# Octonion feed-forward: gate/up tables read as 128 adjacent columns, down table laid by tile

### What is the reference?

```python
def ternary_dequant(W):
    scale = jnp.mean(jnp.abs(W))
    Wq = scale * jnp.clip(jnp.round(W / scale), -1.0, 1.0)
    return W + jax.lax.stop_gradient(Wq - W)

def oct_ternary_linear(xp, W):
    Wq = ternary_dequant(W)
    M = jnp.einsum('jik,jod->koid', S_OCT, Wq)      # S_OCT: 8x8x8, entries 0, 1, -1
    return jnp.einsum('...id,koid->...ko', xp, M)

xp = x.reshape(B, T, 8, 64)
gate = oct_ternary_linear(xp, w_gate).reshape(B, T, -1)   # 8 components of 170
up = oct_ternary_linear(xp, w_up).reshape(B, T, -1)
h = jax.nn.silu(gate) * up
out = oct_ternary_linear(h.reshape(B, T, 8, 170), w_down).reshape(B, T, 512)
```

### Which lines change?

Tile m of the gate/up stage becomes the 128 adjacent columns 128m to 128m+127 of GU; GU itself is laid as before. Hidden value 128m+p now stands in row p of tile m, so DN has to be laid to match: its DRAM table is read as rows (component and hidden value) of 64 floats, and a transfer lays those rows of one component that fall in one tile. A component spans two or three tiles, which gives 18 pieces for each of 8 output components: 144 transfers of up to 128 rows of 256 bytes, where there were 64 of 16 rows of 2,816 bytes. The table transfers are spread evenly over 19 weight loads, where they stood behind the first 16.

```diff
-        dn_table = nc.dram_tensor("dn_table", (2, P, OM * OD), F32, kind="Internal").ap()
+        dn_table = nc.dram_tensor("dn_table", (2, OCT * OHP, OD), F32, kind="Internal").ap()
...
+        def hidden_rows():
+
+            out = []
+            for m in range(OM):
+                for i in range(OCT):
+                    lo, hi = max(OHP * i - P * m, 0), min(OHP * (i + 1) - P * m, P)
+                    if lo < hi:
+                        out.append((m, i, lo, hi))
+            return out
...
-                sync.dma_start(dn_table[s], t[:, 2, :]).then_inc(table_out, 16)
+                sync.dma_start(dn_table[s].rearrange("(p m) d -> p (m d)", m=OM), t[:, 2, :]).then_inc(table_out, 16)
...
-            todo = [(i, k) for i in range(OCT) for k in range(OCT)]
+            blocks = [(i, k) for i in range(OCT) for k in range(OCT)]
+            rows = [(m, i, lo, hi, k) for m, i, lo, hi in hidden_rows() for k in range(OCT)]
+            loads = STREAM - IN_BLOCKS - 2
             for n in range(IN_BLOCKS + 2, STREAM):
                 load_w(n)
-                for i, k in todo[:4]:
+                g = n - IN_BLOCKS - 2
+                for i, k in blocks[len(blocks) * g // loads:len(blocks) * (g + 1) // loads]:
                     s, j = int(sign[i][k] < 0), i ^ k
                     sync.dma_start(f(GU[64 * (i % 2):64 * (i % 2) + 64, :, i // 2, OHP * k:OHP * (k + 1)]),
                                    gu_table[s, 64 * (j // 4):64 * (j // 4) + 64, j % 4]).then_inc(gu_in, 16)
-                    sync.dma_start(f(DN[OR * i:OR * i + OR, k, :, :].rearrange("p m d -> p (m d)")),
-                                   dn_table[s, OR * j:OR * j + OR, :].rearrange("p (m d) -> p m d", d=OD)
-                                   ).then_inc(dn_in, 16)
-                todo = todo[4:]
-            assert not todo
+                for m, i, lo, hi, k in rows[len(rows) * g // loads:len(rows) * (g + 1) // loads]:
+                    s, j = int(sign[i][k] < 0), i ^ k
+                    row = OHP * (j - i) + P * m
+                    sync.dma_start(f(DN[lo:hi, k, m, :]), dn_table[s, row + lo:row + hi, :]).then_inc(dn_in, 16)
...
-                    w = GU[:, g, t, m::OM]
+                    w = GU[:, g, t, tile(m)]
...
-            pe.wait_ge(dn_in, 16 * OCT * OCT)
+            pe.wait_ge(dn_in, 16 * OCT * len(hidden_rows()))
```

### Where does the old version spend its time?

How to read it: one execution, slowest core, us unless ns; L and a number is a source line. 1 busy time by engine, 2 the same in 40 slices (tenths; PEclk the granted TensorE clock), 3 DMA queues, 4 the chain that set the end, 5 groups by cost and what they waited for, 6 DMA issues and landing times.

```text
span 523.5 us, 5968 instructions
## 1 busy us (share of the span) xinstructions
PE 509.4 (97%) x2229; PEld 421.4 (80%) x2229; DVE 222.7 (43%) x356; ACT 156.3 (30%) x251; POOL 182.1 (35%) x178
## 2 busy tenths in 40 slices
PE   8999989998999999999999999999999999999995
PEld 7878766665688888888888888887899999999884
DVE  3778995889751111111111343433953211122443
ACT  5558745233222122121212243222113333222000
POOL 4426698679423031121303123111312223332110
PEclk9999999999999999999999999999999999999999
DMA  8220152000016441513325051100000000000111
GB/s 296 111 81 14 68 167 80 1 0 2 0 44 177 108 135 28 163 55 108 99 64 153 22 152 41 52 28 1 1 0 1 0 0 1 0 1 1 50 51 60
DMA packets 20949, 31.61 MB, mean 60 GB/s; under 512 B 3008, under 2 KB 13248, under 8 KB 20928
## 3 DMA queue, kind: packets, MB, share of 16 engines
q1 hardware_dynamic: 20928, 31.33, 19.3%
HBM read 27.06 MB, written 4.26 MB: 60 GB/s over the span
## 4 chain that ended last, share of the span: by engine, by line
PE 82%; DVE 6%; issue 4%; POOL 4%; ACT 2%; DMA 1%; SPq 0%; POOLq 0%; DVEq 0%; ACTq 0%
PE ps L758 18%; PE ps L756 18%; PE ps L757 18%; PE ps L1030 9%; PE ps L1031 9%; PE ps L1062 3%; PE ps L1060 3%; DVE xn L1076 1%; POOL RH L408 1%; DMA xr<-x_rows 1%; DVE yg L1230 1%; PE ps L764 1%; POOL RL L410 1%; DVE AL L1303 1%; DVE S L1217 1%
## 5 line engine op out<-in xcount | busy, mean ns | idle before, releaser
L756 PE MATMUL ps<-AH,WH 128*128 128x512 f32 (+1 forms) x320 | 123.7, 387 | 0.5 <-DVE AL L286 0.5
L758 PE MATMUL ps<-AH,WL 128*128 128x512 f32 (+1 forms) x320 | 123.8, 387 | 0.0
L757 PE MATMUL ps<-AL,WH 128*128 128x512 f32 (+1 forms) x320 | 122.7, 383 | 0.0
L500 POOL TENSOR_TENSOR WL<-wraw,WH 128x1024 fp32r<-128x1024 f32 x18 | 43.4, 2411 | 156.5 <-ACT WH L675 122.1
L1030 PE MATMUL ps<-AH,GU 128*128 128x512 f32 (+1 forms) x184 | 77.8, 423 | 0.0
L1031 PE MATMUL ps<-AL,GU 128*128 128x512 f32 (+1 forms) x184 | 76.8, 418 | 0.0
L1275 DVE TENSOR_TENSOR hraw<-gbuf,ps 128x512 f32 (+1 forms) x28 | 19.2, 687 | 125.3 <-PE ps L758 125.3
L756 PEld LDWEIGHTS ps<-AH,WH 128*128 128x128 f32 x320 | 60.4, 189 | 14.4 <-issue 1.1
L757 PEld LDWEIGHTS ps<-AL,WH 128*128 128x128 f32 x320 | 60.3, 188 | 13.9 <-issue 0.2
L758 PEld LDWEIGHTS ps<-AH,WL 128*128 128x128 f32 x320 | 60.2, 188 | 12.4
L1031 PEld LDWEIGHTS ps<-AL,GU 128*128 128x128 f32 x184 | 64.1, 348 | 0.0
(11 more groups left out here) (148 smaller groups left out, 687.8 us busy)
## 6 DMA issues: line engine op xcount, KB each, us to landing
wraw<-w_stream SPq DMA_DIRECT2D x25, 512.0 KB, 3.7
GU<-gu_table SPq DMA_DIRECT2D x64, 88.0 KB, 2.9
DN<-dn_table SPq DMA_DIRECT2D x64, 44.0 KB, 2.6
out<-xr SPq DMA_DIRECT2D x8, 256.0 KB, 2.0
xr<-x_rows SPq DMA_DIRECT2D x3, 512.0 KB, 7.4
oraw<-oct_raw SPq DMA_DIRECT2D x1, 1056.0 KB, 9.8
wraw<-w_out SPq DMA_DIRECT2D x2, 512.0 KB, 3.7
gu_table<-tpos SPq DMA_DIRECT2D x2, 352.0 KB, 4.1
```

The lines of the kernel that those rows point to most:

```text
L500: pool.tensor_tensor(WL[:, slot, :], wraw[:, slot, :], f(WH[:, slot, :]), ALU.subtract).then_inc(w_lo, 1)
L756: pe.matmul(out_ap, sH, mH, start=start, stop=False)
L757: pe.matmul(out_ap, sH, mL, start=False, stop=False)
L758: return pe.matmul(out_ap, sL, mH, start=False, stop=stop)
```

### How fast was the old version?

| what | value |
|---|---|
| median time, 3 runs | 525.75 us (525.08 to 526.57) |
| span of the profiled execution | 523.5 us |
| PE (TensorE matmul) busy | 509.4 us, 97% of the span |
| PEld (TensorE weight load) busy | 421.4 us, 80% |
| VectorE, ScalarE, GpSimd busy | 222.7, 156.3, 182.1 us |
| chain that ended last, PE's share | 82%; the gate/up lines L1030 and L1031 9% each |
| granted TensorE clock | 9 (90% or more) in all 40 slices |
| gate/up table transfers | 64 of 88 KB, median 2.9 us to landing |
| down table transfers | 64 of 44 KB, median 2.6 us to landing |

### What was predicted before the run?

TensorE was taken to bound the kernel, paced in gate/up by stationary-operand loads; 6.4 to 8.7 us (512-column matmuls) plus 4.2 us (256-column) gave 10.6 to 12.9 us, taken as 11.7 us: 514.0 us, range 511.5 to 517.5.

### What happened to the run time?

Run time went down by 2.2%.

The changed kernel takes 514.06 us (median, 512.86 to 515.2) against 525.61 us (525.75 with the first three runs alone): 0.9775 of the time before, 95% interval 0.9756 to 0.9795, or 11.55 us less. The profiled execution's span is 510.8 us, where it was 523.5 us.

What follows compares the result with a forecast made beforehand.

Steps and rivals of the forecast that it cites:

- the pacemaker of the gate/up stage: Gate/up stage on TensorE: loading the stationary operand, 347 ns per GU tile, sets the pace, one matmul each 0.252 us.
- The sum: Gate/up stage: savings on 512-column and 256-column matmuls together, 10.6 to 12.9 us, of which 11.7 us was taken.
- The 256-column term: Start of the gate/up stage: 32 matmuls of 256 columns save 0.13 us each, 4.2 us.
- The 512-column pace: Gate/up stage: 336 matmuls of 512 columns save 0.019 to 0.026 us each, 6.4 to 8.7 us.
- the two expected: Paces read from stages with adjacent columns: 0.233 us in the MLP's down stage, 0.226 us in the octonion down stage.
- the pace before: Gate/up stage before the change, 430 to 470 us: 159 loads in 40 us, one matmul each 0.252 us.
- 80 extra issues: SyncE's queue: 80 extra table transfers at 0.59 us each, about 47 us more, spread over 19 loads and expected to hide.
- The strongest way to end slower: SyncE's queue: 144 transfers at 1.89 us take 272 us, time about 640 us; chance of slower overall 0.03.

### Why was the prediction right?

**The cause.** The change made the kernel 11.55 us faster (525.61 to 514.06 us) because a stationary operand of adjacent columns is loaded fast enough to hide behind its matmul, and one whose columns lie 44 bytes apart is not. With the columns alone made adjacent and the old table transfers kept, the kernel took 513.64 us; with every 11th column again and the new transfers kept, 525.52 us. The columns account for the whole of the gain; what the transfers add or take can't be told from zero, with an interval of 0.8 us either way.

**What bounded the stage.** The prediction read the weight load as the pacemaker of the gate/up stage: loads filled 40 of 40 us there, and 256-column matmuls came no faster than those of 512. That was right. With the load at 188 instead of 347 ns, the 256-column matmuls went from 0.25 to 0.12 us each, and those of 512 columns from 0.255 to 0.233 us, while the load's share of its stretch fell to 24.16 of 30 us. A busy TensorE at 97% before and after says nothing of this; the engine was busy with matmuls that started late.

**The sum.** It was read from stages of the same kernel whose columns were adjacent: 6.4 to 8.7 us for 336 matmuls of 512 columns and 4.2 us for 32 of 256, 11.7 us in all. Measured in the stage: 7.73 and 4.13 us, 11.86 us in all. The 256-column term is a third of the gain from less than a tenth of the matmuls, since a short matmul hides less of its load: with quick loads it comes every 0.12 us, one of 512 columns every 0.233 us. The 512-column pace came out at the slower of the two expected, 0.233 us, for which the sum gave only 6.4 us. The other 1.3 us come from the pace before, which the prediction read as too quick: of the 159 loads counted from 430 to 470 us two were under way when the stretch began, and the 157 that began in it are 0.255 us apart and not 0.252. That gives 0.022 x 336 = 7.2 us; the rest lies in the first 96 matmuls of 512 columns, between which the four tiles are transposed and which saved 0.027 us each. So the mechanism and the range held, while it was luck that the two misses nearly cancelled and put the time (514.06 us) within 0.1 us of the 514.0 us forecast.

**Nothing took the gain back.** The consumers of the stage (SiLU, product, split) were each busy for about a third of it and kept up, and the 45.6 us from the first down matmul to the end moved up as a block.

**The transfers.** The prediction put 80 extra issues at 0.59 us each, 47 us of SyncE's queue, to be hidden. Hidden they were, but the term was mis-sized: the finer transfers took 0.465 us each on average (median 0.427), and all table issues together rose by 30 us. Seven of the weight loads were issued 0.6 to 3.1 us after their buffer came free, and their blocks still lay 12 us or more before they were used. The first two blocks had only about 2 us to spare, as they had before the change. The strongest way to end slower, each transfer holding the queue for 1.89 us, did not come up: the longest of the 144 took 0.606 us.

**What the prediction did not say: how far apart is too far.** It spoke of adjacent against not adjacent. With columns 8 bytes apart the load took 196 ns and the kernel 513.79 us (one run), as good as adjacent; with 16 bytes, 308 ns and 519.31 us (one run), with 4.33 us more in the stage than adjacent columns; with 44 bytes, 347 ns and 525.5 us. The Trainium skill's page "SBUF — State Buffer" (section "Door 1: The DMA port swizzle") states that SBUF is read in lines of 16 bytes and that two accesses to a line are needed for full pace. The trace agrees on the side of the border: two columns in 16 bytes cost 8 ns, one column in 16 bytes costs 120 ns. The next sentence of that section of the Trainium skill gives four fp32 values as the distance that is free; here four values (16 bytes) were not free, and the measurement decides. That the count of columns in 16 bytes is what matters is not shown: no step between 8 and 16 bytes was run. Why one column in each 16 bytes costs 308 ns and one in each 44 bytes 347 ns is not settled by these runs either.

### What carries over to other kernels?

Read a stage's limit from the spacing of matmul starts and from whether the weight loads fill the stretch; a load record much longer than in other stages of the same kernel (347 against 188 ns) points at the operand's layout, and the other stages price the repair. Where an fp32 stationary operand is a strided slice, relabel the hidden dimension so that its columns lie together and pay for it in the next table's layout, which here cost 30 us of SyncE's queue and no time that could be measured. If a gap must stay, columns 8 bytes apart were still free here, and 16 bytes hurt mainly the short matmuls.

### What was not expected of the hardware?

A load of 308 ns (columns 16 bytes apart) cost 512-column matmuls almost nothing (0.69 us in 336), since loads overlap: they started every 0.233 us with each lasting 0.308 us, and the stretch read as fully busy with loads. So a weight load that fills its stretch is not yet proof that it sets the pace: the spacing has to be compared with that of a stage with quick loads. The same overlap makes a count of loads in a stretch too high by those under way at its start, two of 159 here. And the transfers of up to 128 rows of 256 bytes took less queue time each (0.465 us on average) than those of 16 rows of 2,816 bytes (0.615 us); they also carry fewer bytes, and which of the two counts was not tested.
